# A graph network's last stage: who issues the loads of its input blocks, and into how many buffers

## The diff under test

POOL no longer issues the loads. ACT does: those of units 0 to 2 at step 402 (once unit 12's x1 and x1T are in DRAM), and those of unit w+3 right behind the output store of unit w, for which it also waits until unit w has used its buffers. The buffers are three for each of x1T and x1 (six slices of `gath`) instead of eight. The output buffers, three before, stay three.

```diff
-RL, RZ = 8, 3
-    xT_l = [gath[:, i, :] for i in range(GQ)] + [xT_u]
-    x_l = [t[:, UB * D:2 * UB * D] for t in eT_c] + [t[:].rearrange("p t n -> p (t n)") for t in h] + [
-        hT_u, z_u[:].rearrange("p j n -> p (j n)"), xT1_u]
+    xT_l, x_l = [gath[:, i, :] for i in range(3)], [gath[:, 3 + i, :] for i in range(3)]
...
     def gpsimd(pool):
-        def load_last(w):
-            cols, n = last_columns(w)
-            r = w % RL
...
         def fast():
-            for w in range(RL):
-                load_last(w)
             for w in range(len(LAST_UNITS)):
                 nc.gpsimd.tensor_tensor(sumT[:, cols], sumT[:, cols], deg[:, cols], ALU.mult).then_inc(l_mean, 1)
-                if w >= 2 and w + RL - 2 < len(LAST_UNITS):
-                    load_last(w + RL - 2)
...
     def scalar(act):
+        def load_last(w):
+
+            cols, n = last_columns(w)
+            r = w % 3
+            if w == 0:
+                act.wait_ge(pre_add, NQ)
+                act.wait_ge(x1_out, 16 * len(UNITS))
+                act.wait_ge(x1T_out, 16 * len(UNITS))
+            if w >= 3:
+                act.wait_ge(l_hidden, w - 2)
+                act.wait_ge(l_z, w - 2)
+            act.dma_start(xT_l[r][:, 0:n * P], v["x1T_d"][:, cols]).then_inc(l_xT_in[r], 16)
+            act.dma_start(x_l[r].rearrange("p (j n) -> p j n", n=D)[:, 0:n, :],
+                          v["x1_d"][cols, :].rearrange("(j p) n -> p j n", p=P)).then_inc(l_x_in[r], 16)
...
         def last_step(w, k):
             if k == 6:
                 act.dma_start(v["out"][last_columns(w)[0], :].rearrange("(j p) n -> p j n", p=P),
-                              z[:, 0:n, :]).then_inc(l_out[w % RZ], 16)
+                              z[:, 0:n, :]).then_inc(l_out[w % 3], 16)
+                if w + 3 < len(LAST_UNITS):
+                    load_last(w + 3)
...
         def fast():
                 unit_step(s)
+                if s == UNITS[-1][2] + U_LEN + 1:
+                    for w in range(3):
+                        load_last(w)
                 for w, k in LAST_AT.get(s, ()):
                     last_step(w, k)
```

More of the change, by code:

```diff
@@ L715, in build_edges @@
     a_in = [sem(f"av_in{r}") for r in range(RT)]
-    l_xT_in, l_x_in = ([sem(f"l_{n}{i}") for i in range(RL)] for n in ("xT_in", "x_in"))
-    l_out = [sem(f"l_out{i}") for i in range(RZ)]
+    l_xT_in, l_x_in, l_out = ([sem(f"l_{n}{i}") for i in range(3)] for n in ("xT_in", "x_in", "out"))
     l_mean, l_hidden, l_relu, l_y, l_z, l_var, l_sd, l_rs, l_norm, l_dv = (
@@ L833, in fast @@
             sp.wait_ge(dg_io, 64 * len(UNITS))
-            for r in range(RZ):
-                sp.wait_ge(l_out[r], 16 * len(range(r, len(LAST_UNITS), RZ)))
+            for r in range(3):
+                sp.wait_ge(l_out[r], 16 * len(range(r, len(LAST_UNITS), 3)))
         def general(sp):
@@ L1055, in last_step @@
                 n, x = last_columns(w)[1], w % 2
-                z = z_l[w % RZ].rearrange("p (j n) -> p j n", n=D)[:, 0:n, :]
+                z = z_l[w % 3].rearrange("p (j n) -> p j n", n=D)[:, 0:n, :]
                 dve.wait_ge(l_y, w + 1)
[L1058 to L1062, removed]
+                if w >= 3:
+                    dve.wait_ge(l_out[w % 3], 16 * (w // 3))
+                dve.wait_ge(l_x_in[w % 3], 16 * (w // 3 + 1))
+                V.scalar_tensor_tensor(z, ps_y[x][:, 0:n * D].rearrange("p (j n) -> p j n", n=D), 0.0, x_l[w % 3].rearrange("p (j n) -> p j n", n=D)[:, 0:n, :], ALU.max,
                                        ALU.add).then_inc(l_z, 1)
@@ L1251, in last_step @@
                     pe.wait_ge(l_relu, w - 1)
-                pe.wait_ge(l_xT_in[w % RL], 16 * (w // RL + 1))
-                T.matmul(o, w1[:, 0, :], xT_l[w % RL][:, 0:n * P], start=True, stop=False)
+                pe.wait_ge(l_xT_in[w % 3], 16 * (w // 3 + 1))
+                T.matmul(o, w1[:, 0, :], xT_l[w % 3][:, 0:n * P], start=True, stop=False)
                 pe.wait_ge(l_mean, w + 1)
@@ L1410, in last_step @@
                 n, x = last_columns(w)[1], w % 2
-                z = z_l[w % RZ].rearrange("p (j n) -> p j n", n=D)
+                z = z_l[w % 3].rearrange("p (j n) -> p j n", n=D)
                 act.wait_ge(l_rs, w + 1)
```

## The program it belongs to

```
m_in = concat(h_node[src], h_node[dst], h_edge);  m = silu(m_in @ mW1 + mb1) @ mW2 + mb2
agg  = segment_sum(m, dst);  h_new = silu(concat(h, agg) @ uW1 + ub1) @ uW2 + ub2
x    = layernorm(x + layernorm(x + h_new, gamma, beta))                 # layer 0
agg  = segment_sum(x[src], dst) / max(deg, 1)
x    = layernorm(x + relu(relu(concat(x, agg) @ W1 + b1) @ W2 + b2))    # layer 1
```

## Baseline

| what | value |
|---|---|
| time, median of 3 runs | 2174.91 us (2174.6 to 2175.39) |
| time of the profiled execution | 2175.39 us |
| its span | 2173.5 us |
| mean granted TensorE clock | 0.941 |
| PE, DVE, POOL, ACT busy | 91%, 77%, 71%, 66% |
| last gather of the edges | 1994.69 us |
| unit 12 of layer 0 | 2016.67 to 2044.41 us |
| last output store issued | 2165.62 us |

### Its profile

One profiled execution on the slowest core, in us unless ns is written; L12 is line 12 of the kernel. 1 busy time (PEld: TensorE's weight loads), 2 busy tenths in 40 slices (PEclk: granted clock), 3 DMA queues, 4 the chain that ended last, 5 costly groups with the idle time before them and its releaser, 6 DMA issues.

```text
span 2173.5 us, 59820 instructions
## 1 busy us (share of the span) xinstructions
PE 1971.9 (91%) x19664; PEld 1741.0 (80%) x19664; DVE 1664.6 (77%) x5615; ACT 1431.7 (66%) x3734; POOL 1532.8 (71%) x1631
## 2 busy tenths in 40 slices
PE   7889888988898998898998999998999999999886
PEld 7888777777787786787887887988888798999763
DVE  8688877787787787788887788887888788878243
ACT  3677766676586676677776676766776676776123
POOL 7577777777777777777777777777777777775220
PEclk9998988998898899999999999999999999999998
DMA  8476766676677686687787787888788798888861
GB/s 290 141 210 212 196 194 204 184 221 199 191 222 221 176 252 213 205 239 240 212 261 224 204 267 230 266 235 246 223 262 255 212 280 260 253 274 263 299 201 42
DMA packets 301154, 487.81 MB, mean 224 GB/s; under 512 B 120202, under 2 KB 175244, under 8 KB 300840
## 3 DMA queue, kind: packets, MB, share of 16 engines
q10 hardware_dynamic: 94017, 245.03, 34.1%
q1 hardware_dynamic: 154823, 129.94, 20.1%
q0 software_dynamic: 52000, 108.96, 19.0%
HBM read 375.62 MB, written 108.13 MB: 223 GB/s over the span
## 4 chain that ended last, share of the span: by engine, by line
POOL 36%; PE 29%; issue 16%; DVE 9%; DMA 5%; ACT 3%; DVEq 1%; ACTq 1%; SPq 0%; POOLq 0%
POOL gath L881 36%; PE ps_l L1195 7%; PE ps_pre L1142 6%; PE ps_cnt L1159 5%; DMA gath<-P_d,src_i 4%; PE ps_sum L1179 4%; DVE edgeK L944 3%; DVE pre L957 1%; DVE edgeL L942 1%; PE ps_pre L1145 1%; DVE sumT L974 1%; DVEq L971 1%; ACT counts L1297 1%; PE ps_p L433 1%; DVE nodeE L934 1%
## 5 line engine op out<-in xcount | busy, mean ns | idle before, releaser
L881 POOL DMA_INDIRECT gath<-P_d,src_i x1535 | 1457.3, 949 | 485.7 <-issue 456.3
L944 DVE TENSOR_SCALAR edgeK<-iotaK,key 128x500 bf16<-128x500 f16 (+1 forms) x1564 | 666.7, 486 | 0.0
L1142 PE MATMUL ps_pre<-wc,eT_c 128*128 128x128 f32 x3128 | 612.1, 317 | 2.4 <-issue 2.4
L1159 PE MATMUL ps_cnt<-edgeK,edgeL 128*128 128x250 bf16 (+1 forms) x3128 | 484.3, 303 | 83.4 <-DVE edgeK L944 45.3
L1142 PEld LDWEIGHTS ps_pre<-wc,eT_c 128*128 128x128 f32 x3128 | 508.1, 204 | 24.5 <-issue 2.6
L1297 ACT ACTIVATE counts<-ps_cnt 128x1000 bf16<-128x1000 f32 x391 | 404.4, 1034 | 171.8 <-issue 79.4
L1179 PE MATMUL ps_sum<-edgeN,h 128*128 128x40 f32 x3128 | 423.6, 286 | 50.0 <-ACT h L1353 49.7
L1179 PEld LDWEIGHTS ps_sum<-edgeN,h 128*128 128x128 f32 x3128 | 393.7, 198 | 74.5 <-ACT h L1353 61.7
L957 DVE TENSOR_TENSOR pre<-ps_pre,gath 128x512 f32<-128x512 f32 x384 | 260.7, 679 | 244.2 <-DMA gath<-P_d,src_i 165.6
L1159 PEld LDWEIGHTS ps_cnt<-edgeK,edgeL 128*128 128x128 bf16 x3128 | 290.5, 102 | 154.4 <-DVE edgeK L944 75.0
L1353 ACT ACTIVATE h<-pre 128x512 f32<-128x512 f32 x391 | 243.7, 623 | 245.3 <-DVE pre L957 241.2
(11 more groups left out here) (173 smaller groups left out, 1427.5 us busy)
## 6 DMA issues: line engine op xcount, KB each, us to landing
eT_c<-eT ACTq DMA_DIRECT2D x193, 512.0 KB
A_d<-counts ACTq DMA_DIRECT2D x168, 384.0 KB
rel_c<-rel_d ACTq DMA_DIRECT2D x193, 240.0 KB
A_v<-A_d SPq DMA_DIRECT2D x70, 448.0 KB
A_v<-A_d SPq DMA_DIRECT2D x111, 256.0 KB
gath<-P_d,src_i POOLq DMA_INDIRECT x1535
A_d<-counts ACTq DMA_DIRECT2D x56, 416.0 KB
Qw<-Q_d SPq DMA_DIRECT2D x56, 180.0 KB
```

The costliest lines, as they stand in the source:

```text
L881: pool.indirect_dma_start(gath[:, q, t * D:(t + 1) * D], None, v["P_d"], bass.IndirectOffsetOnAxis(ap=src_i[g % 2][:, c:c + 1], axis=0)).t ...
L944: last = V.tensor_scalar(edgeK[x][:, ROFF[j]:ROFF[j] + A2 * w], iotaK[j][:, :, 0:A2 * w // KR], key[k][:, q * QT + j:q * QT + j + 1], None ...
L1142: T.matmul(o, eT_c[c % RE][:, e0:e0 + P], wc[:], start=True, stop=False)
L1159: last = T.matmul(o[:, :, w0:w0 + w], edgeL[x][:, j, 0:P], r, start=(j == 0), stop=(j == QT - 1 and q == 0), skip_group_check=True)
```

## Expected

Visits and adds were taken to set the tail's pace. Late loads (+23.4 us) and half-speed clock (+11.9 us) made 35.3 us on 2174.9, so 2210 us, with a range of 2190 to 2228.

## On the chip

Slower: a run takes 1.8% more time than it did.

The changed kernel takes 2214.67 us (median of 4 runs, 2213.88 to 2218.34) against 2175.02 of the kernel before (4 runs on the same chip): ratio 1.0182, 95% interval 1.0168 to 1.0196. Forecast were 2210 us; it is 39.65 us slower where 35.3 had been worked out.

A forecast was written before the change was run, and what follows sets the result against it.

The forecast's parts named there:

- N(w+3): Start of unit w+3's first matmul (step 0 on PE), forecast about 3.1 us behind unit w's output store.
- S(w): Issue of unit w's output store (step 6 on ACT), behind which unit w+3's load stands.
- Term of the way L: From a store's issue on ACT to the step 0 it releases: 3.1 us, bounds 2.7 and 4.7.
- The walk: Tail's steps added up from unit 3's first matmul, eight landings on the path: end 2189.0, +23.4 us.
- the stalls of units 4 and 6: PE's waits for loads in the tail, 3.8 and 1.5 us, claimed hidden behind DVE's adds.
- Term of the clock: PE at half speed after stalls of 3.8 us and more, half a stretch for unit 11: +11.9 us.
- idling of 1.65 us had no such sequel: In the earlier trace's tail, PE's idling of 1.65 us brought no half speed; 2.88 us did.
- the third case: Rival: half speed for all of the tail, +47 us, 2222; up to 2235 with long landings; chance 0.16.
- The rule on first bytes: For DMA loads: first byte after about 0.6 us from ACT, 1 us from POOL; POOL's 3.0 would be 2.6.
- the full-clock case: Rival: stalls in the tail at full clock, +23.4 us, 2198 as a median; chance 0.22.
- the slack case: Rival: DVE's adds hide more stalls in the tail, or waits overlap; slower by under 15 us; chance 0.06.
- The faster case: Rival: quieter time of unit 12, at step 396, gains at most 3.54 us (2171); chance 0.03.

The follow-up runs named there:

- the longer way: The changed kernel, with ACT also waiting until unit w's output store has landed before issuing unit w+3's loads: 2230.86 us, ratio 1.0252.
- filled kernel: The changed kernel, with PE running 24 to 100 idle matmuls while it would wait for a unit's x1T: 2202.04 us, ratio 1.013.

## Looking back

### Why the prediction came out as it did

**What held.** The dependence: N(w+3) follows S(w), from unit 3 on, ten times. With the event moved and everything else kept (loads behind step 4) the loss is gone, with the event kept and the engine changed it is back: that is shown, not argued. The need was even plainer than the prediction put it. It says that a load of no length would hold up units 3 and 9; in the trace before, the store stands behind the matmul for six of the ten pairs (units 3, 4, 5, 7, 8 and 9, by 0.8 to 3.1 us). ACT's added issues cost nothing that the tail shows.

**Landings: misread.** The prediction takes 4.2 us as the longest landing and calls itself wrong if one is longer. The trace before already had longer ones, POOL's load of 2051.67 among them, and others up to 9.1 us:

```profile
gath<-x1T_d POOLq DMA_DIRECT2D x1, 256.0 KB, 5.8
```

In the changed kernel the first six took 5.3 to 12.6 us. That they cost nothing is due to the lead of 12.7 us between the first issue and unit 0's step 0, not to the 4.2.

**Term of the way L: too small.** I took 3.1 us; the ten are 3.06 to 4.12, median 3.77. Eight of them on the path make 5.1 us. The landing was put at 2.6, between the store's 2.2 and POOL's 3.0; behind the store it took 3.2, with the store landed or behind it 2.7. What the step overlooked is that the load is issued 0.5 us after a store of the same size. The experiments show that the neighbour costs this time; whether by the queue or by the transfer engines that both use they don't show.

**Two stalls that were not hidden.** The walk has the stalls of units 4 and 6 hidden behind DVE's adds. Its interval from the store of unit 1 to that of unit 2, 9.4 us, was measured as 9.61, but that agreement is luck. Between the same two steps 6 on ACT lie 8.86 us where nothing stalls (loads behind step 4) and 11.39 with the longer way; from unit 3 to unit 4 it is 10.69, 12.97 in the changed kernel, and 14.15. Both intervals move with the way, so the two stalls were hidden only in part.

**Term of the clock: too small, and made up for by the walk.** I took half speed for 6.8 us behind five long stalls and half of one more, 11.9 us. Where the filled kernel ran at full clock, it shows what the walk's intervals really are:

| interval | walk, full clock | changed kernel | filled kernel |
|---|---|---|---|
| N(3) to S(1) | 8.7 | 10.48 | 8.71 |
| S(1) to S(2) | 9.4 | 9.61 | 8.87 |
| N(5) to S(3) | 8.1 | 9.48 | 7.83 |
| S(3) to S(4) | 11.6 | 12.97 | 11.15 |
| N(7) to S(5) | 8.1 | 9.76 | 7.53 |
| N(8) to S(6) | 10.2 | 11.75 | 9.42 |
| N(9) to S(7) | 4.3 | 5.65 | 5.97 (half speed) |
| N(10) to S(8) | 4.3 | 6.00 | 4.22 |
| N(11) to S(9) | 4.3 | 6.03 | 4.27 |
| N(12) to last store | 7.7 | 7.81 | 7.33 |

The changed kernel is 12.8 us over the walk, which looks like the 11.9 forecast. But with unit 9 put at 4.25 like its neighbours the filled column is 3.1 us under the walk. So the walk's steps were 3.1 us too long, half of it in the adding up (by the durations that it lists, 8.7, 9.4, 8.1 and 10.2 come to 8.6, 9.2, 7.8 and 9.8), and the clock cost about 16 us, an estimate. The two errors nearly cancel; that is luck.

The step that missed is "idling of 1.65 us had no such sequel", from which short stalls got none. In the changed kernel all ten did, with first pairs of 1.77 to 2.05 us, the wait of 1.33 us too. The prediction also let the whole slow stretch fall on work; behind unit 3's stall the clock was already down while PE waited, and the interval grew by 1.8 us where 2.9 were forecast. The Trainium skill (TensorE: Matmul & The Clock Gate, HAM oscillation) tells of a matmul loop whose waits for a DMA, some 3 to 5 us each, make every burst start cold. The trace agrees: the seven waits of 3.0 us and more were all followed by first pairs of 2.04 or 2.05 us. The prediction stretched this to short stalls. The changed kernel's rows bear that out, other runs do not: a wait of 0.87 us (store and loads swapped, unit 6) was followed by a pair of 1.10, one of 1.55 (filled kernel, unit 11) by 1.13, and one of 0.22 (swapped, unit 11) by 2.04. So the length of the last wait alone doesn't tell which level follows; what does is not shown here. Had I put the tail wholly at half speed, as in the third case, I would have been 7 us too high.

**The rule on first bytes.** By the Trainium skill (DMA: Bandwidth & Descriptors, Specifications) a load from ACT should be about 0.4 us quicker than POOL's, an estimate from its two figures. With no store of the same moment, POOL's landed in 3.0 and ACT's in 2.7, which agrees. Right behind a store, POOL's took 3.1 and ACT's 3.2, so there nothing is left of the difference.

**Together.** 20.3 of walk (23.4 less the 3.1), 16.0 of clock, 5.1 of landing and 0.4 of a later start are 41.8 us; the profiles have 41.64 (2165.62 to 2207.26), the medians 39.65. Of the rivals, the full-clock case is excluded by the clock of 0.75, the third by the clock's return to 1.00 between the waits (ahead of unit 12's too, in 2195 to 2197), and the slack case by the ten waits. The faster case had its price at the load that PE waited for until 2035.20: after the change the same wait ends at 2035.41 and is no shorter (3.85 us of idling for 3.62). Something may have come back elsewhere in unit 12's time: its first matmul came 1.4 us later than before (2018.09 for 2016.67) and its end at the same moment (2051.65 for 2051.67). That lies within the 0 to 3.5 us kept for it; whether the loads no longer issued there are the reason wasn't tried, and runs differ by as much.

### What to carry to other kernels

When buffers are cut or a load is moved, list for each use the event that now releases its load and subtract: event of unit w against need of unit w+n, minus one landing. Where that is negative, move the load to an earlier event of the same engine, or give it one more buffer; here either took back the whole loss (ratios 1.0002 and 0.9997) at no cost that could be measured. In a chain of such stalls count the clock too: here it was over a third of the loss, by the estimate above.

### What I had not expected of the hardware

A row of DMA issues from ACT was quick (0.4 to 0.8 us each) for six, and then 2.3 to 2.8 us for every x1T load and 0.5 to 1.6 for every x1 load, while the x1T loads landed after 11.6 us (median of seven) beside SP's transfers; the engine stood still for all of it (ACT 5.9 us late). And of transfers of 256 KB issued by ACT some 0.5 us apart the later one takes longer: the load 0.5 us behind a store (3.2 for 2.7), the store 1.3 us behind two loads (3.5 for 2.2). POOL's load, issued as close behind ACT's store, took 3.1 for 3.0.
